# The product with V in five visits of key tiles (0) (1) (2) (3, 4) (5, 6, 7) in place of (0, 1) (2) (3) (4, 5) (6, 7)

## The diff under test

Key tile 0 is multiplied before units 5 and 6 of the scores, key tile 1 before units 7 and 8, key tile 2 before units 9 and 10, key tiles 3 and 4 before units 11 and 12, and key tiles 5, 6 and 7 before unit 13. The call for key tile 5 stands by itself since the call for tiles 6 and 7 has an order of its own. The matmuls, and their order among the key tiles, are the same.

```diff
                 scores(3, 4)
-            values(0, 1)
+            values(0)
             scores(5, 6)
             if first:
                 pe.wait_ge(qk_evac, 8)
                 turn_norm(pe, 1)
-            values(2)
+            values(1)
             scores(7, 8)
             if first:
                 turn_norm(pe, 2)
-            values(3)
+            values(2)
             scores(9, 10)
             if first:
                 pe.wait_ge(xt_ready, 4)
                 turn_norm(pe, 3)
-            values(4, 5)
+            values(3, 4)
             scores(11, 12)
+            values(5)
             values(6, 7)
```

## The program it belongs to

```python
x = _layernorm(resid_stream, ln_w, ln_b)
q = jnp.einsum('bsd,hde->bshe', x, W_q) + b_q
k = jnp.einsum('bsd,hde->bshe', x, W_k) + b_k
v = jnp.einsum('bsd,hde->bshe', x, W_v) + b_v
scores = jnp.einsum('bqhe,bkhe->bhqk', q, k) * scale
scores = jnp.where(causal, scores, -jnp.inf)
pattern = jax.nn.softmax(scores, axis=-1)
z = jnp.einsum('bhqk,bkhe->bqhe', pattern, v)
attn_out = jnp.einsum('bqhe,hed->bqd', z, W_o) + b_o
```

## Where the time went without the edit

| | before |
|---|---|
| time, median of 3 runs | 1099.04 us (1098.75 to 1099.82) |
| the profiled execution, its own time | 1098.83 us |
| its span in the trace | 1097.1 us |
| granted TensorE clock, mean | 0.983 |
| TensorE (PE) busy | 1021.7 us (93%) |
| weight loads (PEld) busy | 765.8 us (70%) |
| VectorE (DVE) busy | 862.3 us (79%) |
| ScalarE (ACT) busy | 739.1 us (67%) |
| GpSimd (POOL) busy | 740.1 us (67%) |
| chain that ended last | PE 55%, DVE 27%, issue 14% |

### One profiled run, no edit

The page is one execution under the profiler, slowest core; times in us unless marked ns, Lnnn a source line. Parts: engine busy times, 40 slices in busy tenths (PEclk is TensorE's granted clock), DMA queues, the critical chain, the costliest instruction groups (busy, mean ns, idle before and its releaser), DMA issues.

```text
span 1097.1 us, 50146 instructions
## 1 busy us (share of the span) xinstructions
PE 1021.7 (93%) x19084; PEld 765.8 (70%) x19084; DVE 862.3 (79%) x2052; ACT 739.1 (67%) x1540; POOL 740.1 (67%) x725
## 2 busy tenths in 40 slices
PE   4799999999999999999999999999999988899986
PEld 2577777777777777777777777777777766454543
DVE  6878888888888888888888888888888876367574
ACT  3666666666666666666666666666666656667664
POOL 5797777777777777777777777777777734344644
PEclk8999999999999999999999999999999989999998
DMA  7678888778888788888888887888888863232422
GB/s 164 170 205 203 216 207 196 197 194 196 194 201 197 195 197 199 194 198 194 201 196 196 195 197 194 195 197 198 197 195 199 196 135 84 55 73 49 96 49 67
DMA packets 132766, 188.78 MB, mean 172 GB/s; under 512 B 46720, under 2 KB 60032, under 8 KB 132736
## 3 DMA queue, kind: packets, MB, share of 16 engines
q1 hardware_dynamic: 132736, 188.40, 71.6%
HBM read 133.39 MB, written 21.36 MB: 141 GB/s over the span
## 4 chain that ended last, share of the span: by engine, by line
PE 55%; DVE 27%; issue 14%; ACT 2%; DVEq 1%; DMA 1%; POOL 0%; SPq 0%; ACTq 0%
PE ZB L748 19%; DVE PTZ L1045 13%; PE SPS L722 9%; DVE SSB L1082 7%; PE SPS L723 6%; PE ZB L706 5%; PE ZB L774 3%; PE SPS L706 3%; PE SPS L939 1%; DVE NM L1082 1%; PE ZB L954 1%; PE SPS L913 1%; PE ZB L948 1%; PE ZB L931 1%; PE ZB L939 1%
## 5 line engine op out<-in xcount | busy, mean ns | idle before, releaser
L1082 DVE CUSTOM_DVE_ANT_0 SSB<-SPS,MASK 128x640 f32<-128x640 f32 (+7 forms) x512 | 375.6, 747 | 128.5 <-PE SPS L723 117.0
L722 PE MATMUL SPS<-KHP,QS 128*128 (+2 forms) x768 | 326.4, 431 | 20.1 <-DVE NM L1082 15.4
L1380 ACT ACTIVATE PRL<-SSB,NM 128x640 f32<-128x640 f32 (+3 forms) x256 | 253.4, 990 | 111.3 <-DVE NM L1082 107.7
L748 PE MATMUL ZB<-PTZ,VR 32*64 32x256 f32 (+3 forms) x12288 | 270.4, 308 | 16.0 <-DVE PTZ L1045 14.4
L748 PEld LDWEIGHTS ZB<-PTZ,VR 32*64 32x64 f32 x12288 | 229.2, 132 | 49.4 <-issue 38.3
L723 PE MATMUL SPS<-KLP,QS 128*128 (+2 forms) x768 | 261.3, 348 | 0.0
L1045 DVE STREAM_TRANSPOSE PTZ<-PRL 128x640 f32<-128x640 f32 (+3 forms) x256 | 257.7, 1027 | 0.0
L1380 ACT ACTIVATE PRS<-SSB,NM 128x128 f32<-128x128 f32 (+3 forms) x256 | 143.1, 559 | 137.6 <-DVE NM L1082 133.5
L722 PEld LDWEIGHTS SPS<-KHP,QS 128*128 128x128 f32 x768 | 145.6, 190 | 101.5 <-issue 69.7
L513 POOL TENSOR_TENSOR QS<-RAW,QS 64x512 fp32r<-64x512 f32 x128 | 165.2, 1290 | 10.3
L532 POOL TENSOR_TENSOR PTZ<-PTZ,RSB 128x512 f32<-128x512 f32 x64 | 81.1, 1288 | 133.2 <-ACT PTZ L1391 132.8
(11 more groups left out here) (178 smaller groups left out, 1209.6 us busy)
## 6 DMA issues: line engine op xcount, KB each, us to landing
VR<-v_scratch SPq DMA_DIRECT2D x248, 256.0 KB, 7.0
KHP<-KHP SPq DMA_DIRECT2D x64, 256.0 KB, 3.2
KLP<-KLP SPq DMA_DIRECT2D x64, 256.0 KB, 4.1
v_scratch<-V SPq DMA_DIRECT2D x32, 512.0 KB, 7.1
RSB<-rcp_scratch SPq DMA_DIRECT2D x64, 256.0 KB
XTB<-xt_scratch SPq DMA_DIRECT2D x62, 256.0 KB, 4.4
XW<-xt_scratch SPq DMA_DIRECT2D x30, 512.0 KB, 7.5
VR<-gate_scratch SPq DMA_DIRECT2D x16, 512.0 KB, 5.9
```

The costliest lines, as they stand in the source:

```text
L722: pe.matmul(SP_[n % 2][:, c0:c0 + wc], q, kh[:, c0:c0 + wc], start=True, stop=False)
L748: last = pe.matmul(ZB[h * DH:(h + 1) * DH, i, t0 * TR:QT * TR], VR[rows, j, kt, h * DH:(h + 1) * DH], turned_block(h, kt, j, rows, t0), st ...
L1082: v.tensor_tensor_reduce(out=SSB[n % 2][:, 0:w], in0=SP_[n % 2][:, 0:w], in1=MASK[:, S - w:S], scale=1.0, scalar=BIG, op0=ALU.add, op1=ALU ...
L1380: act.activation(exps_of(n), SSB[n % 2][:, 0:w], ACT.Exp, bias=NM[:, col:col + 1], scale=-1.0, accum_out=L[:, col:col + 1]).then_inc(exp_d ...
```

## A guess before measuring

TensorE, all but always busy, was taken as the bound, with only its waits to win. 0.34 us a step, less up to 0.07, gave 8 to 10 us in 30 steps; taking 9 gave 1090 us, range 1085 to 1098.

## Timing with the edit

Run time went down by 1.0%.

| | before | after |
|---|---|---|
| time, median | 1099.23 us (1098.75 to 1099.82, 4 runs) | 1087.81 us (1086.51 to 1089.80, 4 runs) |
| ratio | | 0.9899, 95% interval 0.9887 to 0.9911 |
| span of the profiled execution | 1097.1 us | 1086.2 us |
| TensorE busy | 1021.7 us | 1016.4 us |
| VectorE busy | 862.3 us | 870.4 us |

The kernel is 1.0% faster, by 11.4 us. (The lines of VectorE's and ScalarE's code stand one line lower in the changed kernel: L1045 is L1046, L1082 is L1083.)

A forecast was written before the change was run, and what follows sets the result against it.

The forecast's parts named there:

- TensorE's two waits: TensorE idle per loop step: 0.45 us before key tile 0, 0.27 us before next unit 0; 13.5 and 9.8 us in all.
- its masks about 1.7 us earlier: VectorE, idle for 1.68 us until unit 5, masks that unit about 1.7 us earlier.
- its transposes then wait for key tiles: VectorE's transposes of units 2 and 8 wait for key tiles 1 and 4, some 0.3 to 0.9 us each.
- over 1 us of lead is left at unit 11: VectorE still begins the mask of unit 11 over 1 us before the old 513.41.
- the mask of unit 14 then ends before TensorE asks for it: VectorE's lead lasts to unit 14, so TensorE's wait before next unit 0 goes: 0.34 us a step.
- the first wait: TensorE's 0.45 us before key tile 0 stays: unit 15's transpose follows unit 2's mask, which itself waits for TensorE's scores.
- nothing turns it slower: Slower case: transposes delay VectorE's masks of units 11 to 14, doubling the unit 0 wait: 1109 us; chance of slower 0.10.
- the wait per step: TensorE's wait before next unit 0: 9.8 us in 29 steps, taken as 0.34 us a step.
- a rest: Part of TensorE's wait before unit 0 that stays in some steps: up to 0.07 us a step deducted.

The follow-up runs named there:

- the late part alone: The kernel before with key tile 5 alone moved behind units 11 and 12 of the scores: 1098.43 us, ratio 0.9993.

## Afterwards

### Why the prediction was right, and which of its terms was too small

The prediction was 1090 us, between 1085 and 1098. The change makes the kernel faster, 1087.81 us against 1099.23 (ratio 0.9899, 0.9887 to 0.9911), by the mechanism foretold, and the cause is one wait: in every step of the loop TensorE stood before the next step's unit 0 until VectorE had masked unit 14, and now VectorE is there in time. This is shown from the other side. With the visits left as they were, and only VectorE's mask of unit 14 put ahead of the transpose of unit 12, the kernel took 1086.69 us (ratio 0.9892, 0.986 to 0.9924): the same gain without the change. With both, it took 1085.62 us (0.9898, 0.9866 to 0.9929): the change adds nothing where the wait is already gone. The periods of the loop, from the third step to the last, say it more sharply: 27.37 us a step before, 26.96 with the change, 26.91 with VectorE's swap, 26.89 with both. And the place is shown: from the start of key tile 0 to the last unit of scores, the stretch with all visits of the product with V, a step takes 19.60 us before, 19.62 with the change and 19.60 with VectorE's swap; from there to the projection of q and k it takes 2.67, 2.29 and 2.19.

Point by point:

- That TensorE's two waits, before key tile 0 and before unit 0, were all that the change could win, since its matmuls stay: right. The product with V became no cheaper by being cut elsewhere; moving key tile 5 alone behind units 11 and 12 left the time at 1098.43 us (ratio 0.9993, 0.9976 to 1.001). That TensorE's busy time fell by 5.3 us is no cheaper work: a part of the vanished wait had been counted as busy, because the record of the matmul before it reaches into it by 0.16 us a step. With VectorE's swap alone, where the visits stayed as they were, the busy time of the 28 steps from the third on fell by 6.0 us (746.4 to 740.4), with the change by 4.1.
- That key tile 1 moved behind units 5 and 6 gives VectorE its masks about 1.7 us earlier: 1.5 us measured.
- That its transposes then wait for key tiles, 0.3 to 0.9 us each, and over 1 us of lead is left at unit 11: in part. The transpose of unit 2 waits 0.86 us and that of unit 4 0.53; that of unit 8 waits for nothing that the profile shows; the lead at unit 11 is 0.86 us, not over 1. It shrinks again at unit 13, where VectorE waits 0.33 us for the scores, and at unit 14 it is 0.39 us: a little less than the wait had been, with no margin. That the mask of unit 14 then ends before TensorE asks for it is all but right: about 0.07 us a step of the wait is left.
- That the first wait, before key tile 0, stays: right, 13.5 us before and after in the same stretch.
- That nothing turns it slower: right. VectorE waits 41 us more for key tiles, but off the path that sets the end.

The term that was mis-sized is the wait per step. The prediction took it as 0.34 us from the list of waits, less up to 0.07 for a rest, and came to 8 to 10 us in 30 steps. The change won 0.406 us a step, 11.8 us in 29 steps, and the whole wait is worth 0.46 (the period of before less that of VectorE's swap; 0.49 over the 28 steps that are alike). The 11.4 us of the times lie above that sum and inside the stated range only because the range is wider. Two errors stood against each other. The 9.8 us of the list, shared out over 29 steps, hold 1.8 us of two waits in the last step that the change leaves; the waits before unit 0 are 8.0 us, 0.28 a step. And the list shows too little of each. It counts idle time from the end of the last matmul's record on. In the step that was read it gave 0.27 us, while the starts of the last matmul of unit 15 and the first of unit 0 lay 0.67 us apart, against 0.24 where nothing is waited for: 0.43 us. Another 0.05 lies in the start of what follows unit 0, so that from unit 15 to the projection of q and k 0.48 us is lost. The Trainium skill, Perfetto Trace Analysis, Tensor Engine Instruction (MATMUL, LD_WEIGHTS), says that a matmul's end is reckoned from its size and not observed; the trace agrees: the record of that matmul is 0.40 us long where its successor starts after 0.67, and just as long where it starts after 0.24.

What the second half of the change is for shows only beside the first. The early part alone (key tile 5 kept before units 11 and 12) took 1094.53 us (ratio 0.9972, 0.9954 to 0.9991) and won 0.154 us a step, as VectorE then loses its lead waiting for unit 11; the late part alone won nothing; both together won 0.406. So the lead won at unit 5 has to last the whole way to unit 14, and a later visit that VectorE waits for takes it away again.

Filling the wait with work was less clean than removing it. With the second output projection put before unit 0 and the old visits, the kernel took 1091.76 us (ratio 0.9947, 0.9925 to 0.9969), two thirds of the gain by the period; there the projection of q and k starts 0.16 us late and takes 0.10 us longer. On the changed kernel the same swap won another 0.139 us a step (1082.03 us, ratio 0.9858, 0.983 to 0.9887). About half of that, 0.067, is as much as VectorE's swap takes from the changed kernel, the rest of the wait; the other half goes with TensorE's order, which without a wait takes 2.14 us from unit 15 to the projection of q and k against 2.19. Why the first of these two starts the projection late is open: TensorE gets the release for unit 0 while the output projection still runs, and may then be late in issuing what follows, but no run separates that.

### What to carry to other kernels

On an engine that is nearly always busy, measure a wait by the starts of the two matmuls around it, against the same pair in a dense stretch; the idle time that a list shows can be too little (0.27 us shown here, 0.43 by the starts). And sort a list's sum by place before sharing it out over the steps: 1.8 of its 9.8 us lay elsewhere. Before moving a visit of TensorE, follow the helper engine through the whole step to the place where TensorE waits for it: a lead of 1.5 us at the front was 0.39 at the end, and half of the change alone gave little. And look at the helper's own order first: here one mask put ahead of one transpose was worth as much as recasting the five visits.

### What the runs showed of the hardware that was not expected

The last step of the attention, which stands outside the loop, has pauses of TensorE that the profile gives to nothing ("issue"): 1.59 us in one visit of the kernel before, 1.76 and 1.82 us at two places of the changed one. TensorE's timeline of the changed kernel in that step:

```profile
887.98 0.98 PE L748 MATMUL ZB<-PTZ,VR 32*64 32x96 f32 x48 [1.76 <-issue]
...
891.99 0.86 PE L767 MATMUL ZB<-PTZ,VR 32*64 32x32 f32 x28 [1.82 <-issue]
```

The stretch from the start of the last step's visit on is 210.4 to 215.0 us long in the profiled executions of these kernels, without any order by what was changed; these pauses may be a part of why. It blurs gains of 1 to 2 us in the total time. The period of the loop doesn't have them.

The place of the second output projection matters by itself: between the start of unit 15 and the projection of q and k, without a wait, TensorE takes 2.19 us with unit 0 before the output projection and 2.14 us with unit 0 behind it. The visible part is that projection's 8 matmuls, 0.89 us to the start of what follows in the one order and 0.82 in the other.
